# Cross-attention into a mixture of experts: keys projected in place of queries, and the hand-over to the experts rearranged

**Profile.** One profiled execution on the slowest core, in us unless ns is written; L12 is line 12 of the kernel. 1 busy time (PEld: TensorE's weight loads), 2 busy tenths in 40 slices (PEclk: granted clock), 3 DMA queues, 4 the chain that ended last, 5 costly groups with the idle time before them and its releaser, 6 DMA issues. The chain is left out here.

```text
span 1709.9 us, 23814 instructions
## 1 busy us (share of the span) xinstructions
PE 1526.6 (89%) x7705; PEld 710.1 (42%) x7705; DVE 807.4 (47%) x2212; ACT 412.9 (24%) x485; POOL 356.0 (21%) x477
## 2 busy tenths in 40 slices
PE   7999989999999999999999999999992699999500
PEld 3444434444444444444444444444441344444200
DVE  3566534444444444444444444445442555555254
ACT  2233312112211311221131122113110244444200
POOL 2244300111111111111111111111111332221275
PEclk9999999999999999999999999999996899999855
DMA  6699733354344335334433533443353999999487
GB/s 199 166 235 233 171 78 79 71 119 88 69 95 107 76 73 117 88 69 98 104 76 76 117 85 69 100 102 75 78 112 85 212 295 267 308 288 260 161 272 255
DMA packets 445679, 240.55 MB, mean 141 GB/s; under 512 B 345034, under 2 KB 394959, under 8 KB 445522
## 3 DMA queue, kind: packets, MB, share of 16 engines
q1 hardware_dynamic: 431904, 205.07, 50.0%
q0 software_dynamic: 12672, 35.10, 7.6%
q10 hardware_dynamic: 1074, 0.02, 0.0%
HBM read 104.11 MB, written 51.90 MB: 91 GB/s over the span
## 5 line engine op out<-in xcount | busy, mean ns | idle before, releaser
L44 PE MATMUL sc<-kT,qt 128*128 128x512 f16 (+1 forms) x896 | 315.5, 357 | 4.7 <-DMA qt<-q_dram 3.0
L45 PE MATMUL sc<-kT,qt 128*128 128x512 f16 (+1 forms) x896 | 315.1, 357 | 0.0
L46 PE MATMUL sc<-kT,qt 128*128 128x512 f16 (+1 forms) x896 | 313.3, 357 | 0.0
L46 PE MATMUL acc<-vv,pT 128*128 128x512 f16 x775 | 293.6, 379 | 0.0
L45 PE MATMUL acc<-vv,pT 128*128 128x512 f16 x775 | 293.6, 379 | 0.0
L44 PE MATMUL acc<-vv,pT 128*128 128x512 f16 x775 | 293.5, 379 | 0.0
L891 DVE TENSOR_SCALAR_CACHE_REDUCE s_sb<-sc 128x512 f32<-128x512 f32 (+1 forms) x224 | 141.1, 632 | 246.7 <-PE sc L46 246.7
L816 POOL TENSOR_TENSOR idf<-ia,ic 128x2 f32<-128x2 f32 x32 | 6.3, 196 | 759.2 <-DVE ia L993 759.2
L857 ACT ACTIVATE row<-xs 128x512 f16<-128x512 f32 x32 | 20.2, 630 | 589.2 <-DVE xs L940 589.2
L847 ACT ACTIVATE p_sb<-s_sb,negb 128x3202 f32<-128x3202 f32 x32 | 95.0, 2969 | 253.4 <-DVE negb L899 253.4
L44 PEld LDWEIGHTS sc<-kT,qt 128*128 128x128 f16 x896 | 87.7, 98 | 103.6 <-issue 13.0
(11 more groups left out here) (196 smaller groups left out, 2091.4 us busy)
## 6 DMA issues: line engine op xcount, KB each, us to landing
eo_dram<-o_sb SPq DMA_DIRECT2D x64, 256.0 KB, 4.9
x_raw<-in_x_dram SPq DMA_DIRECT2D x32, 256.0 KB, 3.0
q_dram<-q_st SPq DMA_DIRECT2D x32, 256.0 KB, 2.7
qt<-q_dram SPq DMA_DIRECT2D x32, 256.0 KB, 2.8
x_in<-in_x_dram SPq DMA_DIRECT2D x32, 256.0 KB, 3.0
x_dram<-x SPq DMA_DIRECT2D x32, 256.0 KB, 3.0
rows_dram<-row SPq DMA_DIRECT2D x32, 256.0 KB, 2.2
raw_g<-in_L_ffn_w_gate_dram SPq DMA_DIRECT2D x16, 512.0 KB, 4.9
```

Of the source, the lines that this page charges most:

```text
L44: pe.matmul(out, s_hi, m_hi, start=first, stop=False)
L45: pe.matmul(out, s_hi, m_lo, start=False, stop=False)
L46: return pe.matmul(out, s_lo, m_hi, start=False, stop=last)
```

**Old kernel.**

| what | value |
| --- | --- |
| median of 3 runs | 1710.7 us (1708.77 to 1714.56) |
| profiled execution, its own time | 1711.6 us |
| its span in the profile | 1709.9 us |
| TensorE busy | 1526.6 us, 89% |
| VectorE busy | 807.4 us, 47% |
| ScalarE busy | 412.9 us, 24% |
| first scores matmul | 220.0 us |
| first expert matmul (line 44, tile pg) | 1339.02 us |

**Computes.**

```python
xn  = layernorm(x)
q, k, v = xn @ Wq.T + bq, ctx @ Wk.T, ctx @ Wv.T + bv
x = x + softmax(q @ k.T / sqrt(512)) @ v @ Wo.T + bo
xr = layernorm(x)                       # rows for the experts
probs = softmax(xr @ w_router)          # 16 experts, top 2, first 512 rows of each expert kept
# each expert: (silu(rows @ w_gate) * (rows @ w_fc)) @ w_proj
x = x + weighted sum of the two expert outputs of each row
```

**Patch.** The product of the weights is applied to the context rather than to x, so 3202 keys are projected in setup and no queries. The attention normalises each x tile and transposes it by DMA two tiles ahead. The scattered table has rows of 8 in place of 16 words. The first expert's weights are loaded at the start of the attention. The last tile's probabilities are converted and transposed in two halves, its router rows are transposed on TensorE, and so are all four first tiles of expert 0. The setup's order of weight loads and products also differs, and biases are folded in another way.

```diff
 # setup, SyncE: loads and transposes
+                load_w(w_o, Wo, s_wo)
+                load_w(w_v, Wv, s_wv)
+                load_w(w_q, Wq, s_wq)
+                load_w(w_k, Wk, s_wk)
+                sp.dma_start(xq[:], x_t[0, :, :]).then_inc(s_x, 16)
+                sp.wait_ge(wo_pe, KT)
+                sp.wait_ge(bol_rdy, 1)
+                for n in range(G4):
+                    load_c(n)
+                sp.wait_ge(x_lo, 1)
+                sp.dma_start_transpose(qt[:], q16[:]).then_inc(q_in, 16)
+                for n in range(NK):
+                    transpose_c(n)
...
 # setup, TensorE
+                def keys(n, k, cols):
+                    wait_for(pe, k_lo, KT * (n - 1) + k + 1)
+                    for t in range(KT):
+                        if n == 0 and k == 0:
+                            pe.wait_ge(a_lo, t + 1)
+                        last = three_passes(pe, k_bank[k][:, 0:cols],
                                             (m_w[:, t, 0, k * P:(k + 1) * P], m_w[:, t, 1, k * P:(k + 1) * P]),
-                                            (xnT[:, b, t, :], xnT[:, b, KT + t, :]), t == 0, t == KT - 1)
-                    last.then_inc(mm_pe, 1)
+                                            (cT[:, n % 2, t, 0:cols], cT[:, n % 2, KT + t, 0:cols]), t == 0, t == KT - 1)
+                    last.then_inc(k_pe, 1)
...
-                def step(g, b):
-                    for k in range(G4):
-                        q_mm(g, k, b)
-                        if k > 0:
-                            values(3 * g + k - 1, k - 1, g)
...
+                for n in range(NC):                       # NC = 6
+                    for j in range(G4):
+                        pe.wait_ge(cT_in[j], 16 * (n + 1))
+                    for k in range(KT):
+                        keys(n, k, 512)
+                    for j in range(G4):
+                        values(G4 * n + j)
...
+                for k in range(KT):
+                    keys(NC, k, P + TAIL)
+                values(NK - 1)
...
 # attention, SyncE
-                def load_q(t):
-                    sp.dma_start(qt[:], q_dram[bass.ds(t, 1)].rearrange("a k p c -> p (a k) c")).then_inc(q_in, 16)
+                def transpose_q(t, more):
+                    sp.wait_ge(sc_pe, NCH * t)
+                    sp.wait_ge(q_lo, t)
+                    if more:
+                        load_xq(t + 1)
+                    sp.dma_start_transpose(qt[:], q16[:]).then_inc(q_in, 16)
...
+                def transpose_last():
+                    sp.wait_ge(sc_pe, NCH * NT)
+                    for i, (a, b) in enumerate(parts):
+                        for h, ready in enumerate((p_hi, p_lo)):
+                            sp.wait_ge(ready, NT + i)
+                            sp.dma_start_transpose(pT_last[:, h, a:b], p_hl[:, h, a * P:b * P]).then_inc(pT_part[i], 16)
...
 # attention, VectorE: called after evacuation c of tile t + 1, for tile t + 2
+                def query(t, c):
+                    if c == 3:
+                        dve.wait_ge(q_ld, 16 * t)
+                        dve.bn_stats(st_q[:], xq[:])
+                        ...
+                    if c == 4:
+                        dve.wait_ge(q_rstd, t)
+                        dve.tensor_scalar(shift_q[:], mv_q[:, 0:1], rstd_q[:], 1.0, ALU.mult, ALU.subtract)
+                        dve.drain()
+                        dve.tensor_scalar(xqs[:], xq[:], rstd_q[:], shift_q[:], ALU.mult, ALU.subtract).then_inc(q_xs, 1)
+                    if c == 5:
+                        dve.wait_ge(q_hi, t)
+                        dve.scalar_tensor_tensor(out=q16[:, D:2 * D], in0=xqs[:], scalar=XN_S, in1=q16[:, 0:D],
+                                                 op0=ALU.mult, op1=ALU.subtract).then_inc(q_lo, 1)
...
 # attention, TensorE: router rows of the last tile
+                def rows_T():
+                    for h, ready in enumerate((xs_hi, xs_lo)):
+                        pe.wait_ge(ready, NT)
+                        ...
+                        for k in range(KT):
+                            last = pe.transpose(ps_x[:, KT * h + k, :], row16[:, D * h + k * P:D * h + (k + 1) * P], ident16[:])
+                        last.then_inc(xr_pe, 1)
...
-    TW = 16
+    TW = 8
...
 # experts: weights of expert 0 (loads moved to the start of the attention)
-                load_gf(0)
-                load_p(0)
...
 # experts, SyncE and TensorE: third and fourth tile of expert 0
-                for j in range(2, 4):
+                for j in range(J):
                     sp.wait_ge(g0_in[j], 16)
-                transpose_rows(0)
...
+                for j in range(2, 4):
+                    pe.wait_ge(g0_in[j], 16)
+                    pe.wait_ge((xt_act, xt_dve)[j % 2], 1)
+                    for i in range(2 * KT):
+                        last = pe.transpose(tp[j % 2][:, i * P:(i + 1) * P],
+                                            rows[:, 0, 2 * D * j + i * P:2 * D * j + (i + 1) * P], ident16[:])
+                    last.then_inc(tp0_pe, 1)
```

More of the change, by code:

```diff
@@ L60, in build @@
     SM = float(D) ** -0.5
[L61 removed]
+    assert D == 512 and 0 < TAIL <= 42 and CAP == 512 and NK % G4 == 1 and H == 2 * P
     x_t = x.rearrange("a (n p) d -> (a n) p d", p=P)
@@ L119, in setup @@
+    ident, nhalf, bo_row, s_const = (v[n] for n in ("ident", "nhalf", "bo_row", "s_const"))
     kT, vv, v_tail = v["kT"], v["vv"], v["v_tail"]
-    qt, q_in = v["qt"], v["q_in"]
+    qt, q_in, xq, xqs, q16 = v["qt"], v["q_in"], v["xq"], v["xqs"], v["q16"]
+    NC = NK // G4
+    assert NK == G4 * NC + 1
     with ExitStack() as c:
[L122 to L128, removed]
+        w_o = sb("w_o", [P, KT, D], F32, c)
+        w_v = sb("w_v", [P, KT, D], F32, c)
+        w_k = sb("w_k", [P, KT, D], F32, c)
+        w_q = sb("w_q", [P, KT, D], F32, c)
+        woT = sb("woT", [P, KT, D], F32, c)
@@ L142, in setup @@
+        wq_m = sb("wq_m", [P, KT], F32, c)
+        ones = raw_f[:, 2, 0:P]
         st6 = sb("st6", [P, 6], F32, c)
@@ L165, in setup @@
[L165 to L194, removed]
+        k_bank, v_bank = bank[0:KT], bank[4:4 + G4]
@@ new lines, in setup @@
+        s_wo, s_wv, s_wk, s_wq = sem("s_wo"), sem("s_wv"), sem("s_wk"), sem("s_wq")
+        s_bq, s_bo, s_bv, s_tail = sem("s_bq"), sem("s_bo"), sem("s_bv"), sem("s_tail")
+        s_x = sem("s_x")
+        s_c = [sem(f"s_c{i}") for i in range(G4)]
+        s_zero, s_zr = sem("s_zero"), sem("s_zr")
+        ve_ready, rstd_ready, xs_ready = sem("ve_ready"), sem("rstd_ready"), sem("xs_ready")
+        x_hi, x_lo = sem("x_hi"), sem("x_lo")
+        wo_pe, wo_sb = sem("wo_pe"), sem("wo_sb")
+        wq_rdy = sem("wq_rdy")
@@ new lines, in setup @@
+        g_pe, g_hi, g_lo = sem("g_pe"), sem("g_hi"), sem("g_lo")
+        a_pe, a_hi, a_lo = sem("a_pe"), sem("a_hi"), sem("a_lo")
+        bol_rdy, bo_pe, bo_done = sem("bol_rdy"), sem("bo_pe"), sem("bo_done")
+        tl_t, tl_hi, tl_lo, tl_put = sem("tl_t"), sem("tl_hi"), sem("tl_lo"), sem("tl_put")
+        c_hi, c_lo = sem("c_hi"), sem("c_lo")
+        cT_in = [sem(f"cT_in{i}") for i in range(G4)]
+        k_pe, k_hi, k_lo = sem("k_pe"), sem("k_hi"), sem("k_lo")
+        v_pe, v_hi, v_lo = sem("v_pe"), sem("v_hi"), sem("v_lo")
@@ L225, in _ @@
[L225 to L260, removed]
-                        if k > 0:
-                            store_q(g, k - 1)
@@ L264, in _ @@
[L264 to L275, removed]
@@ L276, in _, with load_w, load_c, transpose_c @@
-                for i in range(2):
-                    sp.wait_ge(q_out[i], 16 * NG * 2)
+                def load_w(w, W, done):
+                    sp.dma_start(w[:], W.rearrange("(k p) d -> p k d", p=P)).then_inc(done, 16)
+                def load_c(n):
+                    sp.dma_start(c_raw[:, n % G4, :], ctx2[n * P:(n + 1) * P, :]).then_inc(s_c[n % G4], 16)
+                def transpose_c(n):
+                    b = (n // G4) % 2
+                    sp.wait_ge(c_lo, n + 1)
+                    if n + G4 < NK:
+                        load_c(n + G4)
+                    wait_for(sp, v_pe, G4 * (n // G4 - 1))
+                    sp.dma_start_transpose(cT[:, b, :, (n % G4) * P:(n % G4 + 1) * P],
+                                           c16[:, n % 2]).then_inc(cT_in[n % G4], 16)
@@ L308, in _ @@
                                    zrow[:]).then_inc(s_zero, 16)
-                def step(g, more_x, last_x):
-                    for k in range(G4):
-                        if more_x and not (last_x and k == G4 - 1):
-                            deviation(G4 * (g + 1) + k + 1)
-                        q_low(g, k)
-                with pool.Fori(0, NG - 2) as g:
-                    step(g, True, False)
-                step(NG - 2, True, True)
-                step(NG - 1, False, False)
+                pool.wait_ge(tl_lo, 1)
@@ L361, in _ @@
                     act.wait_ge(wo_pe, u + 1)
```

(244 more changed lines are left out.)

413 lines of the change are left out of this document (176 added, 237 removed).

**Effect.** Run time went down by 2.8%.

| what | before | after |
| --- | --- | --- |
| median of 4 runs each | 1709.74 us | 1663.32 us |
| ratio, 95% interval | | 0.9723 (0.9695 to 0.9751) |
| span of the profiled execution | 1709.9 us | 1662.8 us |
| start to the first matmul of the projection loop | 56.0 us | 46.6 us |
| from there to the first scores matmul | 164.0 us | 137.4 us |

The stage times are differences of start times in the two traces. They add to -9.4 - 26.6 + 5.3 - 13.8 - 2.6 = -47.1 us, the difference of the spans.

A forecast was written before the change was run, and what follows sets the result against it. The prediction took TensorE to bound the setup loop and the attention. From 1710.7 us it took 29 for setup and 16 for the hand-over and added 1 for the attention: about 1667 us, range 1653 to 1684.

The forecast's parts named there:

- largest term: Setup: fewer matmuls and fewer waits of TensorE in the projection loop were to give about 29 us.
- 96 matmuls fewer: Setup loop: 96 matmuls of 512 columns go, worth 20.7 us; 48 short ones give back about 3 us.
- 12.2 us of waits for transposed x tiles: Setup loop: TensorE's 12.2 us of waiting for transposed x tiles was expected to go nearly all.
- The start of the loop: Setup, hanging on loads and weight products: taken as little changed, a few us either way.
- the attention: Normalisation and query transpose move into the attention: 1 us added, for the second tile alone.
- the hand-over: Idle stretch between attention and experts: was to shrink by 16 us together.
- strongest way to slower: Attention: query late for every tile, a 4.0 us stall on 31 tiles costing 124 us, ending at 1791 us.
- The table read: Between attention and experts: 6.75 us to fall by about 3, with half the bytes and no weights beside it.
- TensorE transposes in place of the DMA: Before the experts: DMA transpose of 8.30 us becomes 16 TensorE transposes and two copies, about 2.5 us; 6 go.
- the gather: Between attention and experts: running beside fewer loads, it was to give 1 us.
- The last router rows: Before the last logits: about 2 of 8.9 us to go as the DMA transpose turns into TensorE transposes.
- The halves of the last probabilities: End of the attention: the 4.0 us wait for the last tile's probabilities should vanish with halves.

**Why the sum was right and the reason for its largest term was wrong.**

The forecast was 1667 us, of 1710.7 us before; 1663.32 us was measured, ratio 0.9723 (0.9695 to 0.9751). Most of the gain, about 34 of some 47 us, comes from projecting the keys instead of the queries: with that part alone the kernel took 1676.66 us beside 1711.39. Its main cause is that two things left the setup loop together: the normalising of the x tiles, with which VectorE's stream had set the pace, and 96 matmuls of TensorE, which is the next limit. From the loop's first matmul to the first scores it took 137.4 us in place of 164.0; with those matmuls and most of the x work left out of the kernel before it took 136.1 us.

**The step that failed: 96 matmuls fewer are worth 20.7 us, and 12.2 us of waits for transposed x tiles go beside them.** This took TensorE for the loop's limit and DMA for the cause of its gaps. With those 96 matmuls left out of the kernel before, it took 1708.75 us, ratio 0.9991 (0.9976 to 1.0006). With most of the DMA transposes of x left out it took 1709.74 us, 0.9987 (0.9967 to 1.0007). With both left out, 1708.32 us, 0.9983 (0.9973 to 0.9993). Only when, beside the matmuls and the transposes, nearly all x tiles of six of the eight groups were not loaded or normalised either did it fall to 1686.70 us, 0.9848 (0.9822 to 0.9875). The limit was the loop's step on VectorE: 4.77 us for one x tile in the trace, with two stops of 0.7 us each for a result from GpSimd and from ScalarE. Over 160 us of loop VectorE worked 100.24 us and waited 59.0 us, each time directly for one of those two engines, which in turn waited 80.5 and 82.0 us for VectorE. The transposes of x that TensorE waited for came late because VectorE delivered x late.

**Why the number still fitted.** Nothing but TensorE limits the loop after: 588 matmuls at 0.216 us, 48 short ones and the two last values make about 132 us, and it ran from 46.6 us to 178.7 us with no gap (windows view of the kernel after):

```profile
46.60:178.70 132.10, 132.06 (x647) 61.10 (x648) 47.98 (x74) 41.60 (x73) 0.20 (x1) 1.00 0.36 76
```

The loop before had a measured length, whatever held it. Measured less counted gives the right difference; dividing it into a matmul term and a wait term gave each a worth that it did not have. Had the change cut matmuls only, the same reasoning would have missed by its whole amount. Nor would the x work alone have done it, by an estimate from these traces: 684 matmuls at 0.216 us take 147.7 of the 162.2 us that the loop before ran, so at most about 14 of the 30 us that it lost could come without fewer matmuls. No run left out the x work alone.

That the total came within 4 us is in part luck. The start of the loop gave 9.4 us that were not counted; 3.3 us lost at its end, 4.3 us more than forecast in the attention and 2.2 us less gained at the hand-over (13.8 us in the traces, of 16) took about as much back.

**What the DMA share hid.** DMA engines were 88% busy over that loop, 100% in a part of it, which looked like a limit. But a context tile's transpose took 3.6 us there and 3.6 us in the kernel after, where DMA was 36% busy (issues view: times the number of them, median us to landing), the kernel before first:

```profile
kT<-c SPq DMA_TRANSPOSE x25, 3.6
```

```profile
cT<-c SPq DMA_TRANSPOSE x25, 3.6
```

So the median transpose was no slower at the high busy share. Nor did the shares of the engines show the limit: VectorE was 63% busy (100.24 of 160 us), TensorE 92%, and VectorE was the limit. The Trainium skill (Perfetto Trace Analysis, Identifying the Most-Contended Engine) takes occupancy as a fair measure of how close VectorE is to its roofline (the most that it could do), and asks for other measures than the busy share for TensorE's matmuls and for DMA. The traces agree with that caution: the two highest busy shares, 92% and 88%, were those of TensorE and DMA. VectorE's 63% still hid that its stream had no time to spare, as work and waits together fill 159.2 of 160 us. The advice of the same page of the Trainium skill, in its section Optimization Strategy, is to look at the gaps of the engine and at what ends each one. The traces agree that this leads to the cause, with 20.1 and 19.1 us of gaps ended by GpSimd and ScalarE.

**Terms that were mis-sized.** The loop's start was taken as little changed; it came 9.4 us earlier (46.6 against 56.0 us). In the trace before, bias products of 4.7 us (lines 566 and 567), single-column products of 3.6 us (line 582) and the product of the last two values, 4.4 us, stood ahead of the loop; the kernel after has 1.1 us of bias products there. At the loop's other end 3.3 us came back: from the loop's last matmul to the first scores it took 5.1 us after and 1.8 us before. The attention was to lose 1 us and lost 5.3. Of these, 2.6 us are the first tile's scores (18.8 against 16.2 us), begun at the half clock after the longer idle time, and 1.7 us the wait for the second query, the kernel before first:

```profile
PE sc L44 <- DMA qt<-q_dram: 3.0, 1, 3.0
```

```profile
PE sc L43 <- DMA qt<-q: 4.7, 1, 4.7
```

**What held.** The queries cost nothing in the steady attention: from 230 to 1200 us TensorE was busy all the time. So the strongest way to slower, a query late for every tile, did not happen.

```profile
230.00:1200.00 970.00, 970.00 (x4996) 450.05 (x4994) 508.96 (x1707) 221.41 (x206) 141.11 (x227) 1.00 0.45 96
```

The hand-over was put at 16 us and made 13.3 us by the times with and without it. The table read gave 2.5 of 3 us. From its end to the first expert matmul it took 12.2 us in place of 19.0, so TensorE transposes in place of the DMA gave 6.8 of the 7 us that they and the gather were put at, although the gather itself was no faster (3.63 and 3.73 us). The last router rows, transposed on TensorE, gave 1.3 of 2 us. The halves of the last probabilities gave 2.8 of 4 us, counted from the last scores to the end of the last product (36.4 against 39.2 us). They cut the wait before that product from 4.0 to 0.6 us, but left a new wait of 1.9 us inside it: the router rows of the tile before are sent to be transposed 6.0 us after that tile's product in both kernels, and the last product, which now starts 1.2 us after it in place of 4.6, reaches their place before they have landed.

**What to carry to other kernels.**

Before a count of matmuls is turned into time, look for the engine whose work and waits together fill the loop, and ask for each wait what it waits for, even if that is an engine that does little; an in-order engine that stops twice per tile for short results can hold a loop at 63% busy. A wait that names a DMA says only what came last: follow it to what let the DMA start. When a change removes work from several engines at once, the length of the new loop can be forecast from its own limit, but the worth of each part cannot be read from the old one, and only cuts of one part at a time tell.

**What the runs showed of the hardware.**

In these traces TensorE's clock fell after idle times of 3.0, 4.7 and 4.9 us, and not after one of 1.7 us. Windows around the start of the attention, before and then after (length, busy us (count) by engine from PE to POOL, clock, DMA share, GB/s):

```profile
216.00:225.00 9.00, 7.32 (x35) 3.16 (x34) 2.22 (x5) 0.98 (x3) 2.88 (x11) 1.00 0.36 91
```

```profile
180.00:190.00 10.00, 6.04 (x16) 2.20 (x17) 1.29 (x4) 0.56 (x2) 2.73 (x11) 0.66 0.42 117
```

In the kernel after, it stood still for 4.9 us before the first scores, and its clock from 180 to 190 us was granted at 0.66 on average; in the kernel before it stood still for 1.7 us, and the clock from 216 to 225 us was 1.00. In both kernels the first matmuls of the second tile's scores started 0.43 us apart, the lower level of 1.2 GHz, after waits of 3.0 us before and 4.7 us after. Cutting TensorE's work can lower its clock too: with a quarter of the query projection left out TensorE waited more, its clock in the loop was 0.94 in place of 1.00, and its matmuls took 0.234 us on average in place of 0.218. That did not set the loop's length, since VectorE held it.
